# A decoder layer with two routed expert layers: the final sums and the last statistics divided over three engines, and rows of the third layer numbered by partition first

### Which function is being tuned?

```python
x = x + attention(layernorm(x), qkv, o_proj, gamma, beta)
x = x + experts_by_token_id(layernorm(x), token_ids, ctx, ctx, ctx)
# third layer: h = layernorm(x) as 1024 rows
probs = softmax(h @ gate_w.T)              # 12 experts
top_w, top_i = top_k(probs, 2)
top_w = top_w / sum(top_w)
for e in range(12):
    out += ((silu(h @ w1[e].T) * (h @ w3[e].T)) @ w2[e].T) * cw[:, e:e+1]
x = x + out
```

### Which lines change?

The rows of `h3_dram` and `y3_dram` are numbered by partition first (row = partition x 8 + tile), so that two tiles of one partition lie side by side, 2 KB in one piece. The constants of the table of choices follow that numbering. Of the 16 columns of comparisons (`at_row`), VectorE makes 11, ScalarE 3 (as Relu(1 - |row - iota|)) and GpSimd 2, where it was 13 and 3. The mean and the variance of the last two tiles come from sums that ScalarE accumulates, no longer from VectorE's statistics instructions. In the last stage the first choice of every second tile (but the first pair's) is weighted by ScalarE and added by GpSimd. In the third layer the last tile's transposes come after the second product of the tile before. The numbers of filling matmuls change, GpSimd computes one subtraction (`gap`), and some semaphores of loads are shared.

```diff
-    POOL_ROWS = 3
+    POOL_ROWS = 2
+    ACT_ROWS = 3
...
-            h3_rows = h3_dram.rearrange("(c p) d -> p c d", p=P)
+            h3_rows = h3_dram.rearrange("(p c) d -> p c d", p=P)
...
-            y3_rows = y3_dram[0:TOPK * T, :].rearrange("(k c p) d -> p k c d", k=TOPK, p=P)
+            y3_rows = y3_dram[0:TOPK * T, :].rearrange("(k p c) d -> p k c d", k=TOPK, p=P)
...
-            pool.wait_ge(R2.s_table, 1)
             pool.wait_ge(R2.s_ready, 1)
+            pool.wait_ge(R2.s_experts, 1)
+            pool.iota(tile_col[:, :], pattern=[[0, TOPK], [1, NT]], base=0, channel_multiplier=0,
+                      allow_small_or_imprecise_dtypes=True).then_inc(s_const, 1)
+            pool.iota(part_row[:, :], pattern=[[T, TOPK]], base=0, channel_multiplier=NT,
+                      allow_small_or_imprecise_dtypes=True).then_inc(s_const, 1)
...
+            pool.tensor_tensor(gap[:, :], top_val[:, :, 0], top_val[:, :, 1], ALU.subtract).then_inc(s_weight, 1)
...
+            for b in range(1, B):
+                t = b * TB + TB - 1
+                pool.wait_ge(s_scaled, b)
+                pool.tensor_tensor(out_sb[:, t, :], y3_sb[:, 0, t, :], x2_sb[:, t, :], ALU.add).then_inc(s_mix_pool, 1)
...
-                for c in range(C if R is R2 else C - POOL_ROWS):
+                for c in range(C if R is R2 else C - POOL_ROWS - ACT_ROWS):
...
-                late_stats(t)
+                if t < late[TB]:
+                    late_stats(t)
                 best_two(t)
-                if t == late[TB]:
+                if t == late[TB - 1]:
...
-            late_variance(B - 1)
+            dve.wait_ge(s_late_act, 3 * TB)
+            dve.tensor_scalar(vareps[:, 3, NT - TB:NT], late_squares[:, :], 1.0 / D, EPS, ALU.mult, ALU.add).then_inc(s_var[3], 1)
...
-            for b in range(B):
-                ts = range(b * TB, (b + 1) * TB)
+                dve.tensor_scalar(top_w[:, k, :], half_tanh[:, :], 0.5 - k, 0.5, ALU.mult, ALU.add).then_inc(s_weight, 1)
+            def first_choice(b, i):
+                t = b * TB + i
                 dve.wait_ge(s_y3_in[0][b], 16)
+                dve.scalar_tensor_tensor(out=out_sb[:, t, :], in0=y3_sb[:, 0, t, :], scalar=top_w[:, 0, t:t + 1],
+                                         in1=x2_sb[:, t, :], op0=ALU.mult, op1=ALU.add).then_inc(s_mix, 1)
+            def second_choice(b, i):
+                t = b * TB + i
+                dve.wait_ge(s_y3_in[1][b], 16)
                 if b == 0:
-                    dve.wait_ge(s_topw, TOPK)
-                for t in ts:
-                    dve.scalar_tensor_tensor(out=out_sb[:, t, :], in0=y3_sb[:, 0, t, :], scalar=top_w[:, 0, t:t + 1],
-                                             in1=x2_sb[:, t, :], op0=ALU.mult, op1=ALU.add).then_inc(s_mix, 1)
-                dve.wait_ge(s_y3_in[1][b], 16)
-                for t in ts:
-                    dve.wait_ge(s_mix, t + 1)
-                    dve.scalar_tensor_tensor(out=out_sb[:, t, :], in0=y3_sb[:, 1, t, :], scalar=top_w[:, 1, t:t + 1],
-                                             in1=out_sb[:, t, :], op0=ALU.mult, op1=ALU.add).then_inc(s_sum, 1)
+                    dve.wait_ge(s_mix, i + 1)
+                elif i == 0:
+                    dve.wait_ge(s_mix, TB + b)
+                else:
+                    dve.wait_ge(s_mix_pool, b)
+                dve.scalar_tensor_tensor(out=out_sb[:, t, :], in0=y3_sb[:, 1, t, :], scalar=top_w[:, 1, t:t + 1],
+                                         in1=out_sb[:, t, :], op0=ALU.mult, op1=ALU.add).then_inc(s_sum, 1)
+            dve.wait_ge(s_weight, 3 + TOPK)
+            for i in range(TB):
+                first_choice(0, i)
+            for i in range(TB):
+                second_choice(0, i)
+            for b in range(1, B):
+                first_choice(b, 0)
+                if b > 1:
+                    second_choice(b - 1, 1)
+                second_choice(b, 0)
+            second_choice(B - 1, 1)
...
-                    if known is None or 2 <= known <= blk.tiles:
+                    if known is None or 2 <= known <= blk.tiles + (1 if blk is X3 else 0):
                         product_transposed(i, m, known)
-                    if known == blk.tiles:
+                    if known == blk.tiles and blk is X2:
...
+            last = range(NT - TB, NT)
+            for t in last:
+                act.activation(h3_sb[:, t, :], x2_sb[:, t, :], ACT.Copy, accum_out=late_sums[:, t - last[0]:t - last[0] + 1]).then_inc(s_late_act, 1)
+            for n, t in enumerate(last):
+                act.wait_ge(s_late_act, n + 1)
+                act.activation(meanvar[:, 3, t, 0:1], late_sums[:, n:n + 1], ACT.Copy, scale=1.0 / D).then_inc(s_late_act, 1)
+            for n, t in enumerate(last):
+                act.wait_ge(s_late_act, TB + n + 1)
+                act.activation(h3_sb[:, t, :], x2_sb[:, t, :], ACT.Square, bias=meanvar[:, 3, t, 0:1], scale=-1.0,
+                               accum_out=late_squares[:, n:n + 1]).then_inc(s_late_act, 1)
             for t in range(NT // 2, NT):
                 third_norm(t)
 
             act.wait_ge(R3.s_slots, 2)
-            act.activation(R3.at_tile[:, :, 0, :], R3.at_tile[:, :, 2, :], ACT.Copy, scale=iota_part[:, 0:1]).then_inc(R3.s_payload, 1)
-            act.wait_ge(s_gap, 2)
-            act.activation(half_tanh[:, :], gap[:, :], ACT.Tanh, scale=0.5).then_inc(s_tanh, 1)
+            act.wait_ge(s_const, 12)
+            for k in range(TOPK):
+                cs = slice(k * NT, (k + 1) * NT)
+                act.activation(R3.at_tile[:, cs, 0, :], R3.at_tile[:, cs, 2, :], ACT.Copy, scale=part_row[:, k:k + 1]).then_inc(R3.s_payload, 1)
+            own = R3.C - POOL_ROWS - ACT_ROWS
+            for n in range(ACT_ROWS):
+                act.activation(row_gap[:, n, :], iota_bf[:, :], ACT.Abs, bias=R3.row_of[:, own + n:own + n + 1], scale=-1.0).then_inc(R3.s_rows_act, 1)
+                act.wait_ge(R3.s_rows_act, 2 * n + 1)
+                act.activation(R3.at_row[:, own + n, :], row_gap[:, n, :], ACT.Relu, bias=R3.carry[:, 0:1], scale=-1.0).then_inc(R3.s_rows_act, 1)
+            act.wait_ge(s_weight, 2)
+            act.activation(half_tanh[:, :], gap[:, :], ACT.Tanh, scale=0.5).then_inc(s_weight, 1)
             expert_scalar(X3)
+            act.wait_ge(s_weight, 3 + TOPK)
+            for b in range(1, B):
+                t = b * TB + TB - 1
+                act.wait_ge(s_y3_in[0][b], 16)
+                act.activation(y3_sb[:, 0, t, :], y3_sb[:, 0, t, :], ACT.Copy, scale=top_w[:, 0, t:t + 1]).then_inc(s_scaled, 1)
...
+                    elif c < own + ACT_ROWS:
+                        pe.wait_ge(R.s_rows_act, 2 * (c - own + 1))
                     else:
-                        pe.wait_ge(R.s_rows_pool, c - own + 1)
...
-                stay_warm(bank[4], 4 if t < NT // 2 else 2)
+                stay_warm(bank[4], 4 if t < NT // 2 else 1)
                 if t % (NT // 2) > 0:
                     gate(t - 1)
                 if (t + 1) % (NT // 2) == 0:
                     gate(t)
+            stay_warm(bank[6], 10)
             choice_counts()
-            stay_warm(bank[6], 30)
+            stay_warm(bank[6], 32)
```

More of the change, by code:

```diff
@@ L78, in decoder_layer @@
         iota_col = sb("iota_col", [P, TOPK * NT])
-        first_row = sb("first_row", [P, TOPK * NT])
+        tile_col = sb("tile_col", [P, TOPK * NT])
+        part_row = sb("part_row", [P, TOPK])
         upto_bf = sb("upto_bf", [P, P], BF16)
@@ L169, in __init__ @@
                 self.s_rows_pool = sem(f"{tag}_s_rows_pool") if tag == "r3" else None
+                self.s_rows_act = sem(f"{tag}_s_rows_act") if tag == "r3" else None
                 self.s_payload = sem(f"{tag}_s_payload")
@@ L195, in decoder_layer @@
         half_tanh = sb("half_tanh", [P, NT])
+        late_sums = sb("late_sums", [P, TB])
+        late_squares = sb("late_squares", [P, TB])
+        row_gap = sb("row_gap", [P, ACT_ROWS, P], BF16)
         top_w = sb("top_w", [P, TOPK, NT])
@@ L207, in decoder_layer @@
         rows_out = sb("rows_out", [P, 4, D])
-        s_ids = sem("s_ids")
+        s_small = sem("s_small")
         s_x = [sem(f"s_x_in{b}") for b in range(B)]
@@ L213, in decoder_layer @@
         s_wattn = sem("s_wattn")
-        s_wv = sem("s_wv")
-        s_wo = sem("s_wo")
-        s_gb = sem("s_gb")
+        s_wvo = sem("s_wvo")
         s_ctx = sem("s_ctx")
@@ L259, in decoder_layer @@
         s_shift = sem("s_shift")
+        s_late_act = sem("s_late_act")
         s_norm3_act = sem("s_norm3_act")
@@ L266, in decoder_layer @@
         s_idx8 = sem("s_idx8")
-        s_gap = sem("s_gap")
-        s_topw = sem("s_topw")
-        s_tanh = sem("s_tanh")
+        s_weight = sem("s_weight")
         s_idsf = sem("s_idsf")
@@ L273, in decoder_layer @@
         s_mix = sem("s_mix")
+        s_scaled = sem("s_scaled")
+        s_mix_pool = sem("s_mix_pool")
         s_sum = sem("s_sum")
@@ L326, in _ @@
```

(40 more changed lines are left out.)

### Where does the old version spend its time?

How to read it: one execution, slowest core, us unless ns; L and a number is a source line. 1 busy time by engine, 2 the same in 40 slices (tenths; PEclk the granted TensorE clock), 3 DMA queues, 4 the chain that set the end, 5 groups by cost and what they waited for, 6 DMA issues and landing times.

```text
span 181.6 us, 3306 instructions
## 1 busy us (share of the span) xinstructions
PE 151.4 (83%) x889; PEld 118.9 (65%) x889; DVE 109.9 (60%) x433; ACT 68.8 (38%) x196; POOL 96.2 (53%) x117
## 2 busy tenths in 40 slices
PE   7799989986899999998599699999999898893000
PEld 5689868864688887797477367777777566562000
DVE  4555777878655554957894366555666555551184
ACT  0547737181366656433230023334333322342000
POOL 6423010147677777640344777777777777766000
PEclk9999999999999999999879999999999999999555
DMA  6899999223623335334130343333333334422595
GB/s 202 275 429 435 387 303 203 85 77 100 195 72 112 98 109 169 120 102 150 40 116 17 103 115 93 116 106 97 99 107 116 81 107 107 116 87 88 186 331 205
DMA packets 13008, 27.49 MB, mean 151 GB/s; under 512 B 2296, under 2 KB 9472, under 8 KB 12480
## 3 DMA queue, kind: packets, MB, share of 16 engines
q1 hardware_dynamic: 8320, 15.35, 25.2%
q0 software_dynamic: 3936, 10.75, 19.2%
q10 hardware_dynamic: 736, 1.19, 1.8%
HBM read 18.76 MB, written 8.52 MB: 150 GB/s over the span
## 4 chain that ended last, share of the span: by engine, by line
PE 54%; DVE 13%; POOL 11%; DMA 11%; issue 6%; ACT 1%; SPq 1%; DVEq 0%; POOLq 0%; ACTq 0%
PE bank L1110 40%; POOL y_rows L437 5%; DMA y_rows<-rows_out,r_dest 4%; POOL rows_in L430 4%; PE bank L1272 3%; PE bank L1186 3%; DMA y_sb<-y_rows 2%; PE bank L1283 2%; DMA xh_sb<-y_rows 2%; DMA rows_in<-h_rows,r_src 2%; PE bank L1292 2%; DVE x_sb L587 1%; DMA x_sb<-in_x 1%; PE bank L1147 1%; DVE x_sb L975 1%
## 5 line engine op out<-in xcount | busy, mean ns | idle before, releaser
L437 POOL DMA_INDIRECT y_rows<-rows_out,r_dest x41 | 40.9, 998 | 14.2 <-issue 9.8
L430 POOL DMA_INDIRECT rows_in<-h_rows,r_src x33 | 32.4, 983 | 16.2 <-issue 8.1
L1110 PE MATMUL bank<-w_sb,rowsT 128*128 x108 | 33.7, 435 | 0.9 <-DVE rowsT L789 0.6
L802 DVE TENSOR_TENSOR prod_sb<-silu_sb,bank 128x160 f32<-128x160 f32 (+1 forms) x41 | 14.5, 354 | 29.3 <-ACT silu_sb L1066 29.3
L1072 ACT ACTIVATE rows_out<-bank 128x256 f32<-128x256 f32 x41 | 15.8, 384 | 29.2 <-PE bank L1110 15.2
L1066 ACT ACTIVATE silu_sb<-bank 128x160 f32<-128x160 f32 (+1 forms) x41 | 13.6, 332 | 32.0 <-PE bank L1110 31.9
L1110 PEld LDWEIGHTS bank<-w_sb,rowsT 128*128 128x128 f32 x108 | 18.4, 190 | 5.6 <-issue 1.3
L785 DVE COPY rowsT<-bank 128x256 f32<-128x256 f32 x39 | 16.5, 422 | 7.3 <-PE bank L1272 6.9
L1110 PE MATMUL bank<-w2a_sb,prodT 128*128 x54 | 18.1, 418 | 2.5 <-ACT prodT L1056 2.1
L1121 PE MATMUL bank<-warm_bf 128*128 128x256 bf16 x122 | 18.3, 308 | 1.2 <-DVE warm_bf L493 1.2
L1110 PE MATMUL bank<-ctx_sb,rowsT 128*128 x56 | 14.7, 385 | 1.9 <-DVE rowsT L785 1.1
(11 more groups left out here) (194 smaller groups left out, 269.7 us busy)
## 6 DMA issues: line engine op xcount, KB each, us to landing
w_sb<-in_w_t SPq DMA_DIRECT2D x1, 3840.0 KB, 16.6
y_sb<-y_rows SPq DMA_DIRECT2D x8, 256.0 KB, 4.5
w2a_sb<-in_w_lo_t SPq DMA_DIRECT2D x1, 1536.0 KB, 23.3
y_sb<-in_w_hi_t SPq DMA_DIRECT2D x4, 384.0 KB, 21.9
ctx_sb<-in_ctx_t SPq DMA_DIRECT2D x1, 1024.0 KB, 6.3
h_rows<-xn_sb SPq DMA_DIRECT2D x4, 256.0 KB, 2.7
xh_sb<-y_rows SPq DMA_DIRECT2D x8, 128.0 KB, 2.8
h_rows<-h_sb SPq DMA_DIRECT2D x4, 256.0 KB, 2.3
```

What stands on the lines that cost most here:

```text
L430: pool.indirect_dma_start(out=blk.rows[j % blk.deep], out_offset=None, in_=blk.src[j * len(blk.src) // blk.tiles], in_offset=bass.Indirect ...
L437: pool.indirect_dma_start(out=blk.dst, in_=rows_out[:, j % 4, :], in_offset=None, out_offset=bass.IndirectOffsetOnAxis(ap=blk.routing.dest ...
L802: dve.tensor_tensor(prod_sb[:, m % 2, 0:blk.width], silu_sb[:, m % 2, 0:blk.width], bank[2 + m % 2][:, factor0:factor0 + blk.width], ALU.m ...
L1110: ins = pe.matmul(dst, a, c, start=(k == 0), stop=(k == len(lhs) - 1))
```

### How fast was the old version?

| | |
|---|---|
| median of 3 runs | 184.27 us (183.63 to 184.69) |
| profiled execution: time | 183.34 us |
| profiled execution: span of the trace | 181.6 us |
| busy: TensorE matmul / VectorE / GpSimd / ScalarE | 83% / 60% / 53% / 38% |
| chain that ended last: TensorE / VectorE / GpSimd / DMA / issue | 54% / 13% / 11% / 11% / 6% |

### Did it help?

The edit cost 2.1% of the run time.

The changed kernel takes 188.28 us (median of 4 runs, 186.90 to 188.54), the kernel before 184.14 us (4 runs): a ratio of 1.0213, 95% interval 1.0162 to 1.0263, 4.1 us slower. The profiled execution of the changed kernel is its fastest, 186.9 us with a span of 185.1 us; that of before took 183.34 us with a span of 181.6 us. What the other three executions of the changed kernel, at 188.2 to 188.5 us, spent beyond the profiled one no trace shows.

The account below looks back on a forecast made before the run. It took VectorE's chain to bound the way between layers, and arrival of results, then VectorE, the last stage. Gains of 0.6, 0.2 and 1.5 us sum to 2.3 us, from 184.27 to 182.0 us, range 180.7 to 183.6.

Parts of the forecast that it names:

- its last stage: Final loads, sums and stores: fewer VectorE operations and earlier loads gain 1.5 us, last pair done near 177.3.
- the statistics and comparisons moved off VectorE: Between second and third layer: statistics give some 0.3 us, comparisons 0.4 us; sum put at 0.6 us.
- the order at the end of the third layer: Third layer's end: next-to-last tile's second product no longer waits for the last tile; about 0.2 us.
- three of 16 operations less: Last stage: three of VectorE's 16 operations, 0.4 us each, go to ScalarE and GpSimd; 1.2 us.
- pieces of 2 KB: Last stage: larger pieces should bring the loads earlier by several tenths of a us.
- The strongest way to slower: ScalarE over a microsecond late, gathers late, GpSimd's additions slow beside VectorE: 185.3 us; chance of slower 0.06.

### Why was the prediction wrong?

The main cause of the measured outcome, 188.28 us against 184.14 us, is GpSimd's drain at the end of the program. A drain is the instruction with which an engine's queue closes the program, and the program ends when all engines are through it. GpSimd's ends some 6.8 us after GpSimd's last instruction, in all eight traces. Before, GpSimd's last instruction was a scatter that ended at 167.6, and the drain ended at 174.3, hidden behind 7 us of loads, sums and stores. The change gives GpSimd an addition that ends at 178.1, so the drain ends at 184.9, 3.4 us after SyncE, with the last store landed, was done. That is nearly all of the 3.5 us between the spans of the two profiled executions (181.6 and 185.1 us). Shown from both sides: with one memset of 0.1 us added to GpSimd's end in the kernel before, it took 2.8 us more (186.94 us), and with the additions moved to VectorE the changed kernel took 2.4 us less (185.83 us).

The step of the prediction that failed is its last stage. It gave that stage a gain of 1.5 us, with the end set by the last sum and its store, and put at nothing what follows GpSimd's last instruction. Measured, the last sum ended at 179.2 instead of near 177.3, and 0.2 us later than before; the drain behind GpSimd's last addition then held the end back by 3.4 us.

Point by point:

- That the statistics and comparisons moved off VectorE would bring the first gather 0.6 us earlier (its two terms, 0.3 and 0.4 us, add up to 0.7): right in kind and rather too small. The way from the last residual sum to the first gather went from 13.19 to 12.17 us in the profiled executions, 0.6 us of it by the statistics' part and 0.4 us by the comparisons. In other kernels it took 11.9 to 12.1 us with this part of the change and 12.7 to 13.0 us without it, so the traces give 0.5 to 1.3 us. The assumption that ScalarE's sums would end near 89.3 was 1.7 us too late; they were there at 87.6, 0.8 us of it because ScalarE's last copy ahead of them already ended that much earlier.
- That the order at the end of the third layer would give 0.2 us: it gave nothing. From the first gather to the end of the last scatter it took 69.78 us before and after, 69.8 to 70.1 us in the five traces with the new order and 69.6 to 69.8 us in the three with the old. No run changed the order alone.
- That the last stage is bound by the arrival of results and then by VectorE, and that three of 16 operations less give 1.2 us: this is where the stage's gain was mis-sized. VectorE's unbroken work from 174.99 to 179.0 was read as a queue of work that shortens with every operation taken off. But the last load landed at 177.84, and VectorE started on its pair at 178.16; in the kernel with the added memset 0.21 us lay between, in the two other kernels with VectorE at all 16 sums 0.45 and 0.51 us. Fewer operations on VectorE could give at most that 0.3 us, and the way of the last rows over ScalarE and GpSimd only lengthened what follows the last landing, from 1.22 to 1.81 us. With the whole last stage back on VectorE (and rows numbered as before) the kernel took 183.83 us, 0.5 us less than with ScalarE still in it (184.36 us).
- That pieces of 2 KB would bring the loads earlier by several tenths: wrong way. The eight loads took 10.05 us after the change and 8.70 us before; the pieces of one load now lie 8 KB apart. The numbering alone made the kernel before 0.8 us slower (185.02 us); taking it out of the changed kernel without the additions on GpSimd gave 1.5 us (184.36 us). With 2 KB pieces one behind the other (and the additions on VectorE) the loads took 8.03 us, in one trace, and that kernel 183.82 us.
- The strongest way to slower (late sums and comparisons on ScalarE, slow additions on GpSimd, 185.3 us) was not what happened: ScalarE was in time, and the additions took 0.72 to 0.87 us. The cost of having GpSimd at work late lay behind its last instruction, where the prediction did not look, and it put the time outside the range.

Taken back one after the other: from 188.28 us, taking the additions off GpSimd gives 2.4 us, the old numbering 1.5 us, the last stage on VectorE 0.5 us, which leaves 183.83 us: 0.4 us under the kernel before (ratio 0.9971, 0.9946 to 0.9997). So much the rest of the change brings, above all the part between the layers; it is little more than the spread of the runs. Why it is not the 0.5 to 1.3 us that the traces show ahead of the first gather is not traced to one cause. The loads of that execution took 9.44 us instead of 8.70, but there is only one trace of the kernel before.

### What carries over to other kernels?

Look at when each engine ends its last instruction, GpSimd above all: work that goes to it near the end of a program is paid with its duration and with a closing drain behind it, here 6.8 us, so give it nothing that ends less than that before the last store lands. Before taking work off an engine that looks busy without a gap, compare the landing of the last input with the start of the work on it; the time between the two is all that less work on the engine can give. Larger pieces in a transfer helped here, if at all, only where they lay side by side in memory (8.03 us against 10.05 us for eight loads); measure the arrival, since a layout that makes pieces larger can also set them apart.

### What did the runs show of the hardware?

- GpSimd's closing drain ended 6.77 to 6.79 us after its last instruction in all eight traces, after a scatter, an addition or a memset alike. The closing drains of TensorE, ScalarE and VectorE are rows of 0.4 to 1.0 us, and that of SyncE of 7 ns. The Trainium skill, "VectorE: DVE Perf Modes", section "The DRAIN you can't avoid", has the drains at a program's start and end at about 12 ns on all five engines; SyncE's 7 ns agrees with that, GpSimd's 7580 ns does not, and the measurement decides.
- The wait in the closing barrier was put down to TensorE's queue in the waits (3.6 and 3.7 us), though TensorE had been done for over 16 us when the wait began; only the starts and durations of the drains showed the late engine.
- A piece of 1 KB took 46 ns on its DMA engine and one of 2 KB 84 ns (medians), so the larger piece is cheaper by the byte. At a distance of 8 KB the mean of the load's pieces was 102 to 104 ns with single ones up to 1.4 us; side by side it was 99 ns, and none was over 0.7 us. With 64 such pieces for each of 16 DMA engines that is an estimated 6.6 and 6.3 us of moving, so most of the difference in arrival (10.05 and 8.03 us) is time in which some engines moved nothing: they were busy 75% and 87% of it.
